# The last batch routed in pieces of 2, 2 and 4 tiles, and the opening of the expert stage reordered

## The edit

The last batch is routed in three pieces of 2, 2 and 4 tiles. The products of the one-hot choice, which GpSimd made for the first half, are all made on VectorE. The orders of TensorE, ScalarE, VectorE and GpSimd in `route_last` are rearranged. The narrow part of the shared MLP's hidden rows (48 of 176) now carries its high and low part in one 128-partition operand, so that a down product takes five matmuls for six; `split_ffn` loads the 48 rows of `sh_down` twice for it. In `experts` the load of the table moves ahead of the second expert's weights in the SP queue, and the memsets clear only pads.

```diff
+MID = P // 2
...
+    PIECES = [(0, 2), (2, 4), (4, 8)]
...
-    hT = [sb(st, f"hT3_{i}", [P, 2, 2, W], F32R) for i in range(2)]
+    hT = [sb(st, f"hT3_{i}", [P, 3, W], F32R) for i in range(2)]
...
-        def products(q):
-            for t in range(QUAD):
-                pool.wait_ge(S["onehot_made"], q * QUAD + t + 1)
-                nc.gpsimd.tensor_tensor(prod_row[:, t], onehot[:, t], row[:, q, t].unsqueeze(1).to_broadcast([P, TOPK, EXPERTS]),
-                                        ALU.mult).then_inc(S["prods_made"], 1)
-                pool.wait_ge(S["prods_made"], 2 * (q * QUAD + t) + 1)
-                nc.gpsimd.tensor_tensor(prod_score[:, t], onehot[:, t], score[:, q, t].unsqueeze(1).to_broadcast([P, TOPK, EXPERTS]),
-                                        ALU.mult).then_inc(S["prods_made"], 1)
-
...
-        products(0)
+        pool.wait_ge(S["entries_made"], 3)
+        table(0, 8)
         add_down(0)
-        pool.wait_ge(S["entries_made"], 3)
-        table(0, 4)
+        table(8, 16)
+        pool.wait_ge(S["entries_made"], 6)
         add_down(1)
-        table(4, 12)
+        table(16, 24)
         add_down(2)
-        table(12, 24)
+        table(24, 32)
         add_down(3)
-        table(24, CHOICES // 2)
+        pool.wait_ge(S["entries_made"], 9)
+        table(32, 40)
         add_down(4)
-        pool.wait_ge(S["entries_made"], 6)
-        table(CHOICES // 2, CHOICES // 2 + 8)
+        table(40, 49)
         add_down(5)
-        table(CHOICES // 2 + 8, CHOICES // 2 + 20)
+        table(49, 58)
         add_down(6)
-        table(CHOICES // 2 + 20, CHOICES)
+        table(58, 62)
         add_down(7)
+        table(62, CHOICES)
...
-        means(0)
-        normed(0)
-        low_rows(0)
-        inner(0)
-        means(1)
-        normed(1)
-        low_rows(1)
-        inner_low(0)
+        means()
+        for t in range(QUAD):
+            normed(t)
+        for i in range(QUAD):
+            low_rows(i)
+        for t in range(QUAD, TILES):
+            normed(t)
         choose(0)
         ranked(0)
+        inner(0)
+        for i in range(QUAD, TILES):
+            low_rows(i)
         slot_rows(0)
+        inner_low(0)
         onehots(0)
+        products(0)
+        entries(0)
         inner(1)
+        choose(1)
+        ranked(1)
         inner_low(1)
-        choose(1)
-        entries(0)
-        inner(2)
-        inner_low(2)
-        ranked(1)
         slot_rows(1)
         onehots(1)
+        products(1)
+        inner(2)
+        entries(1)
+        inner_low(2)
+        choose(2)
+        ranked(2)
         inner(3)
+        slot_rows(2)
+        onehots(2)
         inner_low(3)
-        products(1)
+        products(2)
         inner(4)
+        entries(2)
         inner_low(4)
-        entries(1)
         for j in range(5, LAST):
             inner(j)
             inner_low(j)
...
-            at, h = slice(t * P, (t + 1) * P), hT[j % 2]
-            mm3(bank[2 + t % 2], parts(h, 0, at), parts(dn, 0), True, False)
-            mm3(bank[2 + t % 2], (h[0:TAIL, 0, 1, at], h[0:TAIL, 1, 1, at]), (dn[0:TAIL, 0, 1], dn[0:TAIL, 1, 1]),
-                False, True).then_inc(S["down_made"], 1)
+                pe.wait_ge(S["low"], TILES)
+            at, h, dst = slice(t * P, (t + 1) * P), hT[j % 2], bank[2 + t % 2]
+            mm3(dst, (h[:, 0, at], h[:, 1, at]), parts(dn, 0), True, False)
+            nc.tensor.matmul(dst, h[:, 2, at], dn[:, 0, 1], start=False, stop=False)
+            nc.tensor.matmul(dst, h[:, 2, at], dn[:, 1, 1], start=False, stop=True).then_inc(S["down_made"], 1)
...
         pe.wait_ge(S["gu_in"], 16)
-        for u in range(6):
-            gated(0, u)
-        for i in range(QUAD):
+        gated(0, 0)
+        gated(0, 1)
+        gated(0, 2)
+        turn(0)
+        turn(1)
+        gated(0, 3)
+        turn(2)
+        turn(3)
+        gated(0, 4)
+        pe.wait_ge(S["rt_in"], 16)
+        logits(0, 0)
+        logits(0, 1)
+        gated(0, 5)
+        logits(1, 2)
+        logits(1, 3)
+        for i in range(QUAD, TILES):
             turn(i)
-        pe.wait_ge(S["rt_in"], 16)
         gated(1, 0)
         gated(1, 1)
-        for t in range(QUAD):
-            logits(0, t)
-            if t < QUAD - 1:
-                gated(1, 2 + t)
-        for i in range(QUAD, 2 * QUAD):
-            turn(i)
+        slots(0)
+        gated(1, 2)
+        gated(1, 3)
+        logits(2, 4)
+        gated(1, 4)
+        logits(2, 5)
         gated(1, 5)
+        logits(2, 6)
+        logits(2, 7)
         pe.wait_ge(S["dn_in"], 16)
-        logits(1, 0)
-        gated(2, 0)
-        logits(1, 1)
-        gated(2, 1)
-        logits(1, 2)
-        down(0, 0)
-        logits(1, 3)
-        gated(2, 2)
-        down(0, 1)
-        gated(2, 3)
-        slots(0)
-        down(0, 2)
-        gated(2, 4)
-        down(0, 3)
-        gated(2, 5)
-        for j in range(1, LAST):
+        for j in range(LAST):
             for t in range(QUAD):
                 down(j, t)
                 if j + 2 < LAST:
                     gated(j + 2, t)
-            if j == 2:
-                slots(1)
             if j + 2 < LAST:
                 gated(j + 2, 4)
+                if j in (0, 2):
+                    slots(1 + j // 2)
                 gated(j + 2, 5)
...
         load_gu(0, 0)
+        sp.wait_ge(sem("table_part"), 16 * CHOICES)
+        sp.wait_ge(sem("scattered"), 16 * TOPK * ((BATCH - 1) * GROUPS + 1))
+        sp.dma_start(table[:].rearrange("p e h w -> p (e h) w"), m["slot_table"].rearrange("(p n) w -> p n w", p=P)).then_inc(S["table_in"], 16)
         load_gu(1, 1)
         sp.wait_ge(S["pads"], 5)
         load_dn(0, 0)
         load_dn(1, 1)
-        sp.wait_ge(sem("table_part"), 16 * CHOICES)
-        sp.wait_ge(sem("scattered"), 16 * TOPK * ((BATCH - 1) * GROUPS + 1))
-        sp.dma_start(table[:].rearrange("p e h w -> p (e h) w"), m["slot_table"].rearrange("(p n) w -> p n w", p=P)).then_inc(S["table_in"], 16)
         load_gu(2, 0)
...
-        nc.vector.memset(inner[:], 0.0).then_inc(S["pads"], 1)
+        nc.vector.memset(inner[:, 1], 0.0).then_inc(S["pads"], 1)
         for k in range(2):
-            nc.vector.memset(gu[k][:].bitcast(F32), 0.0).then_inc(S["pads"], 1)
+            pad = gu[k][:, :, :, 2 * P:GU].rearrange("p a c (w n) -> p (a c) w n", w=2)[:, :, :, TAIL:MID]
+            nc.vector.memset(pad.bitcast(F32), 0.0).then_inc(S["pads"], 1)
             nc.vector.memset(dn_raw[k][:, 1], 0.0).then_inc(S["pads"], 1)
         dve.wait_ge(S["pads"], 5)
```

More of the change, by code:

```diff
@@ L1466, in _ @@
         sp.dma_start(dn_raw[:, 0, :], a["sh_down"][0:P, :]).then_inc(ffn_in, 16)
-        sp.dma_start(dn_raw[0:TAIL, 1, :], a["sh_down"][P:INNER, :]).then_inc(ffn_in, 16)
+        for first in (0, MID):
+            sp.dma_start(dn_raw[first:first + TAIL, 1, :], a["sh_down"][P:INNER, :]).then_inc(ffn_in, 16)
         sp.wait_ge(zeroed, 1)
@@ L1504, in _ @@
         nc.scalar.activation(rt[:, 0], rt_raw[:], ACT.Copy).then_inc(ffn_high, 1)
-        act.wait_ge(ffn_in, 64)
+        act.wait_ge(ffn_in, 80)
         act.wait_ge(padded, 2)
@@ L1541, in route_last @@
     stats = m["stats3"]
[L1542 to L1545, removed]
+    mv = sb(st, "mv3", [P, TILES, 2])
+    var = sb(st, "var3", [P, TILES])
+    rstd = sb(st, "rstd3", [P, TILES])
+    temp = sb(st, "temp3", [P, TILES])
     xn = sb(st, "xn3", [P, QUADS, QUAD, DIM])
@@ L1587, in route_last @@
     block = st.enter_context(nc.Block())
-    turn_bank = [bank[1], psT[1][:], bank[2], bank[3]] * 2
+    turn_bank = [(bank[2], bank[3], psT[1][:])[i % 3] for i in range(TILES)]
+    piece_bank = [psT[0][:], bank[1], psT[1][:]]
     quads = range(QUADS)
@@ L1667, in high_rows, with scores, take_gated @@
                                  ACT.Copy).then_inc(S["high"], 1)
-        def scores(q):
-            act.wait_ge(S["logits"], q + 1)
-            nc.scalar.activation(score[:, q].rearrange("p t n -> p (t n)"), psT[q][:, 0:QUAD * EXPERTS],
+        def scores(i):
+            first, last = PIECES[i]
+            act.wait_ge(S["logits"], i + 1)
+            nc.scalar.activation(score[:, first:last].rearrange("p t n -> p (t n)"), piece_bank[i][:, 0:(last - first) * EXPERTS],
                                  ACT.Sigmoid).then_inc(S["scores_made"], 1)
[L1674 to L1678, removed]
+        def take_gated(j, part):
             k = j % 2
[L1680 to L1685, removed]
+            act.wait_ge(S["gated"], 3 * j + part + 1)
+            if part == 0:
+                if j >= 2:
+                    act.wait_ge(S["inner_low"], 2 * (j - 2) + 2)
+                nc.scalar.activation(gate[k][:, 0], psX[0][:], ACT.Silu).then_inc(S["set_copied"], 1)
+            elif part == 1:
+                nc.scalar.activation(up[k][:, 0], psX[1][:], ACT.Copy).then_inc(S["set_copied"], 1)
+            else:
+                nc.scalar.activation(gate[k][0:MID, 1], bank[0][0:MID], ACT.Silu).then_inc(S["set_copied"], 1)
```

(204 more changed lines are left out.)

29 lines of the change are left out of this document (13 added, 16 removed).

## The program it belongs to

```python
x = x + attention(layernorm(x))
h = layernorm(x).reshape(-1, 512)                       # 4096 tokens
scores = sigmoid(h @ router.T); sc = scores + e_bias    # 64 experts in 8 groups of 8
group_scores = top_k(sc per group, 2).sum(-1)           # the 4 best groups are kept
topk_idx = top_k(sc where the group is kept else 0, 8)  # 8 experts per token
topk_w = scores[topk_idx] / (sum + 1e-20) * 2.5
pos = place of each choice within its expert, in token order
y = per expert: (silu(rows @ w_gate) * (rows @ w_up)) @ w_down    # inner width 176
moe[token] += y * topk_w
shared = (silu(h @ sh_gate) * (h @ sh_up)) @ sh_down
return x + moe + shared
```

## The kernel as it stood

| what | before |
|---|---|
| time, median of 3 runs | 3421.13 us |
| the profiled execution: its own time | 3430.28 us |
| its span | 3428.5 us |
| granted TensorE clock, mean | 0.959 |
| busy: PE, DVE, ACT, POOL | 90%, 69%, 51%, 53% |
| `route_last`, start to the first operation of `experts` | about 2620.3 to 2818.7 us |
| granted clock at 2680 to 2700, 2720 to 2740, 2760 to 2780 us | 0.61, 0.74, 1.00 |

### One profiled run, no edit

How to read it: one execution, slowest core, us unless ns; L and a number is a source line. 1 busy time by engine, 2 the same in 40 slices (tenths; PEclk the granted TensorE clock), 3 DMA queues, 4 the chain that set the end, 5 groups by cost and what they waited for, 6 DMA issues and landing times. The chain is left out here.

```text
span 3428.5 us, 70486 instructions
## 1 busy us (share of the span) xinstructions
PE 3070.2 (90%) x20864; PEld 2673.4 (78%) x20864; DVE 2377.8 (69%) x5266; ACT 1733.7 (51%) x4075; POOL 1811.4 (53%) x3269
## 2 busy tenths in 40 slices
PE   3389999998999998999999889999998858999997
PEld 1279999887888887888888778888887537777786
DVE  2366666767787877677788767777787616777775
ACT  2255665555555554555555455555554224555553
POOL 0053454435556654465555455565552456777775
PEclk8599999999999999999999999999999878999999
DMA  8411010112111111211111121111114348999997
GB/s 285 169 44 41 28 43 28 64 38 87 47 40 40 58 65 38 76 60 43 58 40 40 65 90 41 41 59 41 40 71 157 86 80 218 244 236 239 239 238 160
DMA packets 186355, 323.63 MB, mean 94 GB/s; under 512 B 27361, under 2 KB 105057, under 8 KB 176849
## 3 DMA queue, kind: packets, MB, share of 16 engines
q1 hardware_dynamic: 130096, 227.18, 19.4%
q0 software_dynamic: 41344, 75.72, 12.0%
q10 hardware_dynamic: 14752, 18.88, 1.6%
HBM read 227.28 MB, written 94.51 MB: 94 GB/s over the span
## 5 line engine op out<-in xcount | busy, mean ns | idle before, releaser
L716 POOL TENSOR_TENSOR attnT<-scaled,attnT 128x256 fp32r<-128x256 f32 x256 | 188.1, 735 | 755.0 <-ACT attnT L809 753.8
L983 DVE TENSOR_TENSOR pT<-bank,pT 128x512 fp32r<-128x512 f32 (+3 forms) x768 | 401.5, 551 | 59.4 <-ACT pT L822 57.0
L822 ACT ACTIVATE pT<-bank 128x512 fp32r<-128x512 f32 (+3 forms) x768 | 352.9, 500 | 169.9 <-PE bank L1294 169.6
L965 DVE TENSOR_REDUCE nmax<-psS 128x1 f32<-128x128 f32 (+7 forms) x512 | 383.8, 750 | 20.9 <-PE psS L1279 13.5
L796 ACT ACTIVATE probs<-psS,nmax 128x128 f32<-128x128 f32 (+7 forms) x512 | 389.0, 760 | 11.5 <-DVE nmax L965 11.4
L97 PE MATMUL bank<-pT,lat 128*128 128x256 f32 (+1 forms) x1280 | 368.7, 288 | 0.0
L98 PE MATMUL bank<-pT,lat 128*128 128x256 f32 (+1 forms) x1280 | 361.8, 283 | 0.0
L99 PE MATMUL bank<-pT,lat 128*128 128x256 f32 (+1 forms) x1280 | 360.7, 282 | 0.0
L97 PE MATMUL bank<-wqk,xnT 128*128 128x256 f32 x1024 | 308.9, 302 | 54.2 <-DVE kT L959 53.2
L1294 PE MATMUL bank<-ident,probs 128*128 128x128 f32 x2304 | 342.1, 276 | 7.4 <-DVE pT L983 7.1
L777 ACT ACTIVATE sq<-bank 128x512 f32<-128x512 f32 x256 | 153.5, 600 | 336.2 <-PE bank L99 333.6
(11 more groups left out here) (355 smaller groups left out, 9688.7 us busy)
## 6 DMA issues: line engine op xcount, KB each, us to landing
wqk<-wqk_split SPq DMA_DIRECT2D x32, 1280.0 KB, 6.1
wvo<-wvo_split SPq DMA_DIRECT2D x32, 1024.0 KB, 4.9
gu_raw<-in_w_gate SPq DMA_DIRECT2D x64, 352.0 KB, 4.7
gu_raw<-in_w_up SPq DMA_DIRECT2D x64, 352.0 KB, 6.4
dn_raw<-in_w_down SPq DMA_DIRECT2D x64, 256.0 KB, 3.7
xT_rows<-xrT SPq DMA_DIRECT2D x24, 512.0 KB, 2.6
xs<-xT_rows SPq DMA_DIRECT2D x6, 2048.0 KB, 10.5
wqk_split<-part ACTq DMA_DIRECT2D x10, 1024.0 KB, 7.8
```

The lines of the kernel that those rows point to most:

```text
L716: nc.gpsimd.tensor_tensor(attnT[:, 1, h, at], scaled[u % 4][:], attnT[:, 0, h, at].bitcast(F32), ALU.subtract).then_inc(S["attn_low"], 1)
L822: nc.scalar.activation(pT[u % 2][:, 0, 4 * c:4 * c + k, (n % 2) * P:(n % 2 + 1) * P], psT[c][:, 0:k * P].rearrange("p (j q) -> p j q", q=P ...
L965: nc.vector.tensor_reduce(nmax[:, n % 4:n % 4 + 1], psS[:, n % 2, 0:(t + 1) * P], AX.X, ALU.max, negate=True).then_inc(S["max_made"], 1)
L983: nc.vector.tensor_tensor(pT[u % 2][:, 1][at], psT[c][:, 0:k * P].rearrange("p (j q) -> p j q", q=P), pT[u % 2][:, 0][at].bitcast(F32), AL ...
```

## Expected

GpSimd's 64 scatters and eight adds were taken to set the end of the last stage before the experts. 3421 - 33 (GpSimd) - 9 (table) = 3379 us; with an unseen wait 3381 us, between 3369 and 3395.

## Measured

The edit saved 1.5% of the run time.

| what | before | after |
|---|---|---|
| time, median | 3421.5 us (4 runs) | 3371.41 us (4 runs, 3362.9 to 3373.87) |
| ratio, 95% interval | 1 | 0.9851, 0.9837 to 0.9864 |
| span of the profiled execution | 3428.5 us | 3372.0 us |
| start of the stage (first `bn_aggr`) | 2620.28 us | 2618.34 us |
| first scatter into the table, from that start | 73.7 us | 38.1 us |

The change took 50.1 us off the median. In the profiles the stage is 45.3 us shorter and the opening 5.3 us, 50.6 us together; the remaining 5.9 us between the two spans lie outside the change (1.9 us ahead of the stage, 4.0 us in the experts' loop) and are of the size by which executions differ.

The account below looks back on a forecast made before the run.

Parts of the forecast that it names:

- The first scatter at 2660 us: GpSimd's first scatter into the slot table, last stage before the experts: predicted at 2660 us, 34 us earlier.
- VectorE's extra work lies beside GpSimd's: Last stage before the experts: some 10 us of added VectorE work was to run alongside GpSimd's work.
- GpSimd finishes near 2774 us: End of GpSimd's scatters and adds before the experts: predicted near 2774 us, 33 us earlier.
- 14.5 us with five matmuls: Cycle of the down products that GpSimd's adds wait for: perhaps 14.5 us with five matmuls for six, 15.5 before.
- a gap or two for the later pieces: GpSimd's scatters and adds: later pieces were to add a gap or two, no separate size given.
- the forecast 33: Last stage before the experts: GpSimd was to finish 33 us earlier, near 2774 us.
- The table 9 us earlier: Opening of the experts: table load issued about 1 us after the first weights instead of 10 us in, 9 us saved.
- the experts only shift: Experts' loop: its own chain was to move earlier without otherwise changing; no size of its own.
- The other side: TensorE at its lower clock throughout: cycle about 24 us, last add near 2825 us, time about 3430 us; slower: chance 0.03.

## Afterwards

### Why the prediction was right about the side and the path, and 10 us short

**Main cause.** The kernel became 50.1 us faster because GpSimd, which sets the end of the routing stage with 64 scatters and eight adds, starts its scatters 35.6 us earlier and then waits 8.4 us in place of 19.1. Of the 45.3 us that the stage lost, most stays without the smaller pieces and without the products on VectorE: with two pieces of four tiles and the first half's products back on GpSimd, the stage was still 38.3 us shorter than before. What is left of the change there is the new order of the work and the new down product of the shared MLP (five matmuls on 128 partitions for six, three of them on 48). Undone alone, the small pieces cost 5.5 us of the stage, the products on VectorE 9.1, and a sixth matmul put back 5.3; the two first undone together cost 7.0. These costs do not add up, as a later start eats waits behind it, and no run put the old order or the 48-partition operand back, so the share of the order by itself is not measured.

The traces show where the order acts. VectorE begins the choice of the first piece 13.6 us after the stage's start for 28.9, in front of the shared MLP's products, and the sums follow the one-hot products directly; before, the hidden rows of a block of the shared MLP and the first part of the next choice stood in between. With two pieces of four tiles and the first half's products on GpSimd, but the new order, the first scatter still came 21.7 us earlier than before, of the 35.6: the choice began 12.8 us earlier, the places came 3.0 us sooner behind it, and the first scatter 5.9 us sooner behind the places.

**The first scatter at 2660 us.** It came at 2656.42 us, so the figure held, but the reason that I gave for it carried the smaller part. I had put the earlier start down to a piece of two tiles with its products on VectorE; with both undone, 21.7 of the 35.6 us stayed. That the figure was so close is in part luck.

**VectorE's extra work lies beside GpSimd's.** Nearly: at one place VectorE's order holds GpSimd up. A wait of 4.84 us for the places of the last piece and that piece's comparisons stood in front of the hidden rows of a block, TensorE stopped for 3.83 us, and GpSimd waited 6.91 us for that block.

**GpSimd finishes near 2774 us.** This is the step that failed: it finished at 2762.55 us. The term that I had wrong is the cycle of a block of the shared MLP on TensorE. I put it at 14.5 us with five matmuls, for 15.5 before, and with a gap or two for the later pieces came to 18 us of waiting, about as before. It measured 13.0 us at full granted clock (1.00 in both kernels). GpSimd needs 12.7 to 13.5 us for eight or nine scatters and an add, so it hardly waited for a block that was not held up, and its waits were 8.4 us, 6.91 of them for the one block above.

The cycle lost 2.5 us where I had counted 1. The matmul that is left out accounts for 1.0: with a sixth matmul put back, also on 128 partitions, the cycle was 14.0 us, the waits 13.1 us and the stage 5.3 us longer. The other 1.5 us lie where TensorE changed between weights of 128 and of 48 partitions. Its timeline, before and then after:

```profile
2769.44 0.40 PE L98 MATMUL psS<-dn_sh,hT 128*128 128x512 f32 x1
2769.68 0.39 PE L99 MATMUL psS<-dn_sh,hT 128*128 128x512 f32 x1
2769.99 0.50 PE L97 MATMUL psS<-dn_sh,hT 48*128 48x512 f32 x1
2770.34 0.39 PE L98 MATMUL psS<-dn_sh,hT 48*128 48x512 f32 x1
```

```profile
2730.59 0.40 PE L99 MATMUL psS<-dn_sh,hT 128*128 128x512 f32 x1
2730.82 0.40 PE L100 MATMUL psS<-dn_sh,hT 128*128 128x512 f32 x1
2731.06 0.39 PE L1974 MATMUL psS<-dn_sh,hT 128*128 128x512 f32 x1
2731.29 0.39 PE L1975 MATMUL psS<-dn_sh,hT 128*128 128x512 f32 x1
```

Matmuls start 0.23 us apart, but 0.31 and 0.35 us apart at the change: 0.2 us more, twice in each of a block's four down products, or 1.6 us. The new operand has 128 partitions, and the gaps are gone. This is read from the start times; no run changed the operand alone.

At the end of the stage, the last add is now followed by two scatters that run while it lands: from its issue to the experts' first load it is 13.0 us (12.7 before), but from the end of GpSimd's work only 8.9 for 11.3. The stage gave 45.3 us for the forecast 33.

**The table 9 us earlier, and the experts only shift.** I expected to keep all of the 9 us. The table did come 8.7 us earlier; the second half was wrong. With the second expert's gate and up weights and the down weights of the first two experts asked for directly behind the table, the gather of the first expert's rows took 5.71 us for 3.48; with those loads held back it took 3.65 us. And the gather's issue on GpSimd took 1.99 us for 1.07 with or without those loads; it now begins 0.14 us into VectorE's split of the first weights (1.69 us of subtractions from 2776.76 us), which before was over by then. With the old opening put back the split is over by then again, and the issue took 1.04 us. The opening gave 5.3 us, and with the old opening put back the first product of an expert came 5.5 us later.

**The other side: TensorE at its lower clock for the whole stretch, and a time of about 3430 us.** It did not come. The granted clock was 0.61 at 2680 to 2700 us before, behind a wait of TensorE of 8.5 us for VectorE; after the change it is 0.99 to 1.00 from 2658 to 2698 us, and falls only to 0.84 behind the stop of 3.83 us.

The two misses had opposite signs, +12 and -4 us, and the range of 3369 to 3395 us held the 3371.4 us near its lower edge. With the full 9 us from the opening the time would have been near 3368 us, outside it, so that the range held is in part luck.

**Why products on GpSimd had cost VectorE as well.** The timeline of VectorE in the kernel before, while GpSimd made its products from 2671.25 to 2684.64 us:

```profile
2675.08 1.75 DVE L1840 TENSOR_TENSOR gate<-gate,up 128x512 f32<-128x512 f32 x1
...
2693.07 0.69 DVE L1840 TENSOR_TENSOR gate<-gate,up 128x512 f32<-128x512 f32 x1
```

The same operation takes 1.75 us beside them and 0.69 us without. With two pieces of four tiles and the first half's products on GpSimd the other half shows: four comparisons with two inputs took 4.68 us beside the products for 2.50 us elsewhere, while a reduction with one input kept its 0.67 us. By the Trainium skill, "SBUF — State Buffer", section "Who interferes with whom", a VectorE instruction with two SBUF inputs contends with a GpSimd instruction that reads SBUF, and one with at most one SBUF input, outside the two-port modes, does not. On both points these traces agree.

### What to carry to other kernels

Where an in-order engine with a fixed amount of work sets the end of a stage, find what its first operation waits for and put that chain in front on every engine; an earlier start is worth only what the engine's later waits do not take back (12.8 us of start were 5.5 us of end here). Count the waits behind the start from the new pace of their producers, and that pace from the start times of their operations: five matmuls for six were worth 1.0 us of a block here, and the narrow operand that went with them another 1.5. When a load is moved ahead, look at what it then travels with: 8.7 us of an earlier table became 5.3 because the gather behind it met the weight loads and, by the times, a busy VectorE.

### What the runs showed of the hardware

Both engines pay when GpSimd's products overlap VectorE's two-input operations: VectorE 0.69 to 1.75 us, GpSimd's own product 1.27 to 1.6 or 1.7 us.

A change of the weights between 128 and 48 partitions cost TensorE 0.2 us each time, in matmuls that otherwise start 0.23 us apart at full granted clock.

GpSimd's issue of an indirect transfer, 0.98 us as a rule, was longer where it began while a two-input VectorE operation ran. The timeline of the changed kernel, VectorE first:

```profile
2678.00 0.69 DVE L1863 TENSOR_TENSOR hT<-gate,hT 128x512 fp32r<-128x512 f32 x1
```

```profile
2678.09 1.44 POOL L2028 DMA_INDIRECT slot_table<-entry,table_row  x1 [0.30 <-issue]
```

That is 1.44 us for 0.98, with 0.60 us of the operation left when the scatter began. With 0.47 us left it was 1.31 us (2721.28 us), with 0.32 left 1.18 (2745.44 us). A scatter that was under way first kept its 0.98 us (2720.00 us, the operation 0.34 us behind it). That the one makes the other longer is read from these times and wasn't tried.
